# Masked cross-attention and a ternary feed-forward block on one core: exponents begun part by part, a shorter look-ahead, query masks on GpSimd, the third weight loaded and summed late, fillers in the tail

## The chip, the cores and the metric

The kernel runs on one core of a Trainium2 chip. The core has TensorE (PE, with its weight loads shown apart as PEld), VectorE (DVE), ScalarE (ACT), GpSimd (POOL) and SyncE (SP), which here only issues DMAs. DMAs are issued from SP, from ACT and from POOL. The metric is the device time in microseconds (us) of one execution, the median of several runs; lower is better.

## What is computed

The input is x, 8 batches of 128 rows of 256, and a context of the same shape. First x is normalised and used as the queries of a 16-head attention whose keys and values are both the context; then a feed-forward block with quantised activations and ternary weights follows. Cut to what matters:

```
q = layernorm(x);  k = v = ctx_2048                     # 16 heads of 16
ig, fg = concat(q, k, v) @ Wi + bi, concat(q, k, v) @ Wf + bf
log_D = cumsum(log_sigmoid(fg)) differences (lower triangle) + ig
D  = exp(log_D - rowmax(log_D))
C  = (q . k) / sqrt(16) * D
h  = C / (max(|sum C|, exp(-rowmax)) + eps) @ v         # per head, then normalised over its 16 values
x1 = x + h * ln_scale
y  = act_quant(layernorm(x1))                           # 8 bits, scale per token
gate, up = y @ weight_quant(w_gate), y @ weight_quant(w_up)
hidden   = act_quant(hadamard(silu(gate) * up))         # Walsh-Hadamard over 1024
out      = x1 + hidden @ weight_quant(w_down)
```

`weight_quant` divides a weight by the mean of its absolute values, rounds and clips to -1, 0, 1. So each of the three weights (`wf[0]`, `wf[1]`, `wf[2]`, each 128x2048 in float32) needs one sum over all its elements before it can be used. That sum is reduced over the partitions by a matmul with `ones`.

## The kernel before

Every engine has its own program, written out by hand in order, and the programs meet only at semaphores. An engine never takes a later instruction ahead of a waiting one. The batches are `b` = 0 to 7, and the 16 heads of a batch stand in four groups `j` of four heads, so there are 32 groups `n` = 4b + j.

**The exponents.** The matrix log_D - rowmax of a group is made in PSUM by matmuls: a causal mask (line 696) and a product of two thin operands, `glhs` and `grhs` (line 699). These two are filled by DMAs. Their indicator rows come from `indb` (one DMA on SP, line 351), the others from the tile `parts`, which holds the gate terms split into three bfloat16 parts, written by DVE one after the other (line 963). For each part SP issues three row DMAs (line 358) and POOL two (lines 571 and 572): nine on SP and six on POOL. Groups 0 to 3 don't wait for these DMAs: `opening_exponent` (lines 679, 683 and 689) makes them directly from `parts` with one mask, three wide and twelve narrow matmuls each, after all three parts are there. The groups take turns in two PSUM banks, and ACT evacuates each by an exponential into `dt` (`exps`, line 439), eight groups of which can be held.

**The attention loop.** For each batch PE makes `values` (line 717, the product with the values), `scores` of the next batch (line 708, it reads `qblk`, the queries masked per parity of the head), exponents of later batches, and `natural` (line 739, back to rows). ACT copies the product of `values` out (`evacuate`, line 419), runs exponentials, and takes the squares and a copy of the result of `natural` (`square`, lines 429 and 431). DVE multiplies scores and exponentials (`weighted`, line 991), four per batch, and then in `finish` interleaves the head steps of the last batch, the residual and layernorm steps of an earlier one and the token steps of one still earlier. POOL computes a power per head (line 579) and scales with it. In this kernel the loop stands two batches ahead: in the turn of batch b, PE and ACT make the exponents of batch b + 2, the first of the four ahead of `natural` and `square` and three behind. The queries of batches 2 to 7 are masked on ACT in three pairs of instructions (`head_pairs`, line 384), spread over the first turns.

**The weights.** ACT issues all three loads one behind the other. It sums `wf[0]` and `wf[1]` (line 390), DVE sums `wf[2]` (line 1158) behind the multiplications of batch 0. One matmul (`weight_total`, line 762) reduces all three, `weight_scales` on DVE (lines 974 to 978) makes the scales inside batch 2. In later turns ACT rounds a weight (line 395) and floors it (line 402), DVE writes the ternary form (line 983).

**The feed-forward part.** It runs as a pipeline over batches: gate and up products (line 804), silu on ACT (line 474), product and first Hadamard stage on DVE (lines 1090 and 1097), second on POOL (line 612), transposes (line 796), third stage on DVE (line 1108), the last by matmul (line 830), rounding on ACT, transposes of the integers (line 845), and the down product (line 872), then the result on DVE (line 1147) and a DMA out. Ahead of the end, `last_ints_transposed` (lines 852 and 857) and the down products of batches 6 and 7 stand one behind the other on PE.

**Fillers** are matmuls on a constant tile whose result nobody reads. The kernel has 30 at the start, 10 behind the gate products and 6 ahead of the opening exponents (`keep_busy_late`, line 639).

## Time and profile before

| what | us |
|---|---|
| median of 3 runs | 147.69 (147.38 to 149.17) |
| the profiled execution, its own time | 147.79 |
| its span, first to last instruction | 146.0 |
| PE busy | 120.0 (82%) |
| DVE busy | 118.6 (81%) |
| ACT busy | 95.8 (66%) |
| POOL busy | 74.1 (51%) |

The execution's own time is 1.79 us longer than its span. Busy time of an engine says how long it worked, not whether anyone waited for it; for that the profile has the chain of work that ended last and the idle time ahead of each instruction with what ended it. All positions in the text are us from the start of the span. PE's clock is granted at one of two levels, 2.4 GHz (shown as 1.00) or 1.2 GHz (shown as 0.50).

### The profile page before, as it was taken

Reading aid. Unit: us, or ns where it says so; the run is one execution under the profiler, and the core shown is the slowest. Engines: PE = TensorE matmul, PEld = TensorE weight load, DVE = VectorE, ACT = ScalarE, POOL = GpSimd, SP = SyncE. Lnnn points to the kernel's source line nnn. Section 1 sums busy time; section 2 is a strip of 40 time slices with the busy share of each in tenths; the row PEclk is TensorE's granted clock in tenths of the full one; section 3 lists DMA queues with packets and bytes.
Section 4 is the critical chain, followed back from the end, with each engine's and each line's share of the span. In section 5 each row is a group of like instructions: output and inputs, shape, how many; then the busy total and the mean of one; then the engine's idle time right before and its main releaser. Section 6 shows DMA issues by size and latency. Waiting matters only on the chain.

```text
span 146.0 us, 3214 instructions
## 1 busy us (share of the span) xinstructions
PE 120.0 (82%) x1148; PEld 78.8 (54%) x1161; DVE 118.6 (81%) x308; ACT 95.8 (66%) x140; POOL 74.1 (51%) x88
## 2 busy tenths in 40 slices
PE   6999999997889888877875469739499999989682
PEld 2349646661655455544441328338196968779560
DVE  5794391588376899999999999999999999997831
ACT  6603496378878978979387841826609797876940
POOL 7071036010949496977979989925406064270100
PEclk9999999999999999999999757999959999999977
DMA  4999998100000000000000000000010101101012
GB/s 116 378 419 415 361 260 81 27 2 2 4 0 2 4 0 4 0 0 7 2 0 0 0 0 0 4 0 0 0 38 0 36 7 36 36 4 36 0 36 72
DMA packets 3507, 8.73 MB, mean 60 GB/s; under 512 B 824, under 2 KB 2408, under 8 KB 2852
## 3 DMA queue, kind: packets, MB, share of 16 engines
q1 hardware_dynamic: 2724, 4.99, 10.6%
q10 hardware_dynamic: 576, 3.42, 6.9%
q0 software_dynamic: 192, 0.12, 0.6%
q8 instruction: 9, 0.15, 0.4%
q14 instruction: 6, 0.05, 0.1%
HBM read 6.90 MB, written 1.05 MB: 54 GB/s over the span
## 4 chain that ended last, share of the span: by engine, by line
PE 23%; DVE 16%; POOL 5%; ACT 4%; issue 3%; DVEq 0%; ACTq 0%; POOLq 0%
PE pair L804 6%; PE pair L830 6%; PE pair L872 5%; PE pair L796 3%; DVE ftiny L1116 2%; POOL small L579 2%; POOL cmat L612 2%; ACT wf L501 1%; PE pair L845 1%; DVE x L1025 1%; DVE cmat L991 1%; DVE dt L1108 1%; DVE pair L1090 1%; DVE cmat L1108 1%; DVE cmat L1097 1%
## 5 line engine op out<-in xcount | busy, mean ns | idle before, releaser
L991 DVE TENSOR_TENSOR cmat<-pair,dt 128x512 f32<-128x512 f32 x32 | 20.4, 685 | 11.1 <-ACT dt L439 6.1
L579 POOL TENSOR_TENSOR small<-small,mhalf 128x16 f32<-128x16 f32 x8 | 24.4, 3048 | 8.9 <-DVE small L1018 8.9
L439 ACT ACTIVATE dt<-pair 128x512 f32<-128x512 f32 x32 | 18.4, 606 | 5.6 <-PE pair L689 3.3
L804 PE MATMUL pair<-wq,xqt 128*128 128x512 bf16 x58 | 16.8, 408 | 4.0 <-ACT wf L474 3.3
L830 PE MATMUL pair<-second,dt 128*128 128x128 f32 x112 | 15.5, 297 | 4.6 <-DVE dt L1108 4.6
L830 PEld LDWEIGHTS pair<-second,dt 128*128 128x128 f32 x112 | 15.1, 210 | 6.4 <-issue 5.8
L612 POOL TENSOR_TENSOR dt<-dt 128x512 f32<-128x512 f32 x8 | 10.2, 1292 | 12.1 <-DVE dt L1097 12.1
L612 POOL TENSOR_TENSOR cmat<-cmat 128x512 f32<-128x512 f32 x8 | 10.5, 1330 | 7.3 <-DVE cmat L1097 7.3
L696 PE MATMUL pair<-cmask,identb 128*128 128x512 bf16 x28 | 10.8, 385 | 3.2 <-ACT dt L439 3.2
L635 PE MATMUL pair<-busy 128*128 128x512 bf16 x39 | 11.7, 470 | 1.5 <-POOL busy L546 1.3
L474 ACT ACTIVATE wf<-pair,gsc 128x512 f32<-128x512 f32 x16 | 11.0, 696 | 2.4 <-PE pair L804 2.4
L739 PE MATMUL pair<-second,hts 128*128 128x72 f32 x64 | 8.7, 279 | 4.1 <-ACT hts L419 3.6
L804 PEld LDWEIGHTS pair<-wq,xqt 128*128 128x128 bf16 x64 | 5.8, 102 | 11.4 <-issue 6.7
L423 ACT COPY xqt<-pair 128x256 bf16<-128x256 bf16 x8 | 3.0, 381 | 13.4 <-PE pair L725 13.4
L739 PEld LDWEIGHTS pair<-second,hts 128*128 128x128 f32 x64 | 7.8, 191 | 5.9 <-ACT hts L419 5.4
L872 PE MATMUL pair<-wq,wf 128*128 128x256 bf16 x64 | 9.4, 299 | 1.0 <-ACT wf L501 1.0
L717 PE MATMUL pair<-cmat,vaug 128*32 128x128 f32 x256 | 9.3, 277 | 0.5 <-DVE cmat L991 0.5
L708 PE MATMUL pair<-qblk,ctxt 32*128 32x256 f32 x128 | 9.2, 400 | 0.3 <-DVE gm L952 0.3
L1108 DVE TENSOR_TENSOR dt<-pair,qt 128x512 f32<-128x512 f32 x14 | 9.0, 684 | 0.1
L501 ACT ACTIVATE wf<-pair 128x1024 bf16<-128x1024 bf16 x7 | 7.2, 1022 | 2.8 <-PE pair L845 2.5
L635 PEld LDWEIGHTS pair<-busy 128*128 128x128 bf16 x40 | 4.5, 116 | 7.9 <-issue 4.1
L717 PEld LDWEIGHTS pair<-cmat,vaug 128*32 128x32 f32 x256 | 6.3, 109 | 4.5 <-DVE cmat L991 2.2
(138 smaller groups left out, 284.2 us busy)
## 6 DMA issues: line engine op xcount, KB each, us to landing
vaug<-ctx_in_dram SPq DMA_DIRECT2D x1, 1095.5 KB, 9.9
x<-x_in_dram SPq DMA_DIRECT2D x2, 512.0 KB, 5.6
ctxt<-ctxt_in_dram SPq DMA_DIRECT2D x1, 1024.0 KB, 8.2
wf<-wg_in_dram ACTq DMA_DIRECT2D x1, 1024.0 KB, 5.8
...
```

What stands on the lines that cost most here:

```text
L439: nc.scalar.activation(dt_[:, n % (2 * NJ), :], expo_bank[n % 2][:, :], ACT.Exp).then_inc(exp_ok, 1)
L474: nc.scalar.activation(sg[:, b % 2, 512 * hf:512 * hf + 512], gate_at(b, hf)[:, :], ACT.Silu, scale=gsc[:, b:b + 1]).then_inc(silu_ok, 1)
L579: nc.gpsimd.tensor_tensor(small[:, u, 7, :], small[:, u, 4, :], mhalf[:, :], ALU.pow).then_inc(hfac_ok, 1)
L612: nc.gpsimd.tensor_tensor(to[:, m, :, :], src[:, 0, :, :], src[:, 1, :, :], op).then_inc(bf2_ok, 1)
L635: nc.tensor.matmul(bank[1][:, :], busy[:, 0:P], busy[:, :], start=True, stop=True)
L717: last = nc.tensor.matmul(pvt[VW * h:VW * h + VW, S * j:S * j + S], vaug[:, AW * (NH * b + HG * j + h):AW * (NH * b + HG * j + h) + VW], c ...
L739: last = nc.tensor.matmul(bank[7][:, HG * NW * j:HG * NW * (j + 1)], hts[:, P * j:P * j + P], centre, start=True, stop=True)
L804: last = nc.tensor.matmul(to[:, :], xqt[:, b, c, :], wq[n][:, I * c + 512 * hf:I * c + 512 * hf + 512], start=(c == 0), stop=(c == EC - 1))
L830: last = nc.tensor.matmul(had_at(b)[:, P * k:P * k + P], spread_at(b)[:, P * k:P * k + P], had[:, :], start=True, stop=True)
L872: last = nc.tensor.matmul(down_at(b), lhs[:, P * k:P * k + P], wq[2][:, E * k:E * k + E], start=(i == 0), stop=(i == IC - 1))
L991: nc.vector.tensor_tensor(cmat[:, j, :], qk_bank[j][:, :], dt_[:, (NJ * b + j) % (2 * NJ), :], ALU.mult).then_inc(c_ok, 1)
L1108: nc.vector.tensor_tensor(to[:, m, :, :], even, odd_at(b).rearrange("p (a n) -> p a n", n=P), op).then_inc(it_ok, 1)
```

## The change

Six things are changed together.

1. The opening exponents. The six fillers ahead of them are gone. The masks of groups 0 and 1 go in first, then group 0 takes each of the three parts as soon as that part is written. Groups 1, 2 and 3 follow whole.
2. The look-ahead. In the turn of batch b, PE and ACT make groups 2 and 3 of batch b + 1 ahead of `natural` and `square`, and groups 0 and 1 of batch b + 2 behind them. The lead is 1.5 batches where it was 2. The opening of the loop changes with it.
3. The query masks of batches 2 to 7 are made by POOL (`masked_queries`), for batches 2 to 5 ahead of the operation on `enm`, for 6 and 7 behind it.
4. The rows. Of four head rows per part SP now issues two where it issued three, POOL two where it issued one: six DMAs on SP, nine on POOL.
5. The third weight. Its load moves from ACT's queue, where it followed the other two, to SP behind the row DMAs. Its sum moves from DVE in batch 0 to ACT ahead of the last `evacuate`. It gets a matmul (`down_total`) and scales (`down_scale`) of its own; the product of the two means is no longer made, and `out_scale` on POOL multiplies by the third mean instead. `weight_scales` moves from within batch 2 to behind its four multiplications.
6. The tail. PE gets 8 fillers ahead of the transposes of batch 6, 2 ahead of the last ones and 3 ahead of the last two down products.

```diff
+def ahead(b, n):
+
+    return min(NJ * b + n, B * NJ)
 
...
@@ -354,9 +357,10 @@
             sp.wait_ge(pool_const, 3)
             for n in range(3):
                 sp.wait_ge(parts_ok, n + 1)
-                for h in range(HG - 1):
+                for h in range(HG // 2):
                     sp.dma_start(glhs[HG * n + h:HG * n + h + 1, :, :],
                                  parts[h:P:HG, n, 0, :]).then_inc(rows_in, 16)
+            sp.dma_start(wf[2][:, :], wd_h).then_inc(wf_in[2], 16)
             for b in range(B):
                 sp.wait_ge(outb_ok, b + 1)
                 sp.dma_start(out_h[:, b, :], outb[:, b % 2, :]).then_inc(out_done[b % 2], 16)
...
-            for n, w_h in enumerate((wg_h, wu_h, wd_h)):
+            for n, w_h in enumerate((wg_h, wu_h)):
                 act.dma_start(wf[n][:, :], w_h).then_inc(wf_in[n], 16)
...
-                nc.scalar.activation(wneg[:, :], wf[n][:, :], ACT.Abs, accum_out=wsum[:, n:n + 1]
+                nc.scalar.activation((wq[2] if n == 2 else wneg)[:, :], wf[n][:, :], ACT.Abs, accum_out=wsum[:, n:n + 1]
...
             def round_weight(n):
-                act.wait_ge(wscale_ok, 1)
+                act.wait_ge(wscale_ok, 2 if n == 2 else 1)
```

ACT, the opening and the attention loop:

```diff
-            def exps(b, j):
-                n = NJ * b + j
+            def exps(n):
...
-            for j in range(NJ):
-                exps(0, j)
+            for n in range(NJ):
+                exps(n)
...
             evacuate(0)
-            head_pairs(2, 4)
-            exps(1, 0)
+            for n in range(ahead(1, 0), ahead(2, 0)):
+                exps(n)
             square(0)
...
+            for n in range(ahead(2, 0), ahead(2, 2)):
+                exps(n)
             for b in range(1, LAST):
                 evacuate(b)
-                if b + 2 < B:
-                    exps(b + 2, 0)
+                for n in range(ahead(b + 1, 2), ahead(b + 2, 0)):
+                    exps(n)
                 square(b)
-                if b + 2 < B:
-                    for j in range(1, NJ):
-                        exps(b + 2, j)
-                if b == 1:
-                    head_pairs(6, 8)
-                elif b < LAST - 1:
+                for n in range(ahead(b + 2, 0), ahead(b + 2, 2)):
+                    exps(n)
+                if 1 < b < LAST - 1:
                     n = (b - 2) // 2
                     (floor_weight if b % 2 else round_weight)(n)
+            abs_sum(2)
             evacuate(LAST)
```

POOL:

```diff
             for n in range(3):
                 pool.wait_ge(parts_ok, n + 1)
-                pool.dma_start(glhs[HG * n + HG - 1:HG * n + HG, :, :], parts[HG - 1:P:HG, n, 0, :]).then_inc(soft_in, 16)
+                for h in range(HG // 2, HG):
+                    pool.dma_start(glhs[HG * n + h:HG * n + h + 1, :, :], parts[h:P:HG, n, 0, :]).then_inc(soft_in, 16)
                 pool.dma_start(grhs[12 + n:13 + n, :, :].rearrange("o g w -> o (g w)"),
                                parts[:, n, 1, :]).then_inc(soft_in, 16)
+
+            def masked_queries(lo):
+                for par in range(PAR):
+                    nc.gpsimd.tensor_scalar(qblk[:, lo:lo + 2, :, par, :].rearrange("p b c s -> p c b s"),
+                                            qt[:, :, lo:lo + 2, :], mask[:, par:par + 1], None, ALU.mult
+                                            ).then_inc(qmask_ok, 1)
...
+            pool.wait_ge(qt_ok, 3)
+            pool.wait_ge(qtd_ok, 1)
+            masked_queries(2)
+            masked_queries(4)
             pool.wait_ge(enm_ok, 1)
             nc.gpsimd.tensor_scalar(enme[:, :, :], enm[:, :, :], EPS_M, SQUARABLE, ALU.add, ALU.min).then_inc(enme_ok, 1)
+            masked_queries(6)
...
+                if b == 0:
+                    pool.wait_ge(wmean_ok, 2)
+                nc.gpsimd.tensor_scalar(ft[:, 4:5], ft[:, 1:2], osc[:, b:b + 1], wmean[:, 2:3], ALU.mult, ALU.mult
+                                        ).then_inc(oscale_ok, 1)
```

PE, the opening, the loop, the sum of the third weight and the tail:

```diff
+                if b < 2:
+                    pe.wait_ge(q_ok, PAR)
+                else:
+                    pe.wait_ge(qmask_ok, PAR * (b // 2))
...
-            keep_busy_late(6)
-            pe.wait_ge(parts_ok, 3)
-            for j in range(NJ):
-                opening_exponent(j)
+            opening_mask(0)
+            opening_mask(1)
+            for n in range(3):
+                pe.wait_ge(parts_ok, n + 1)
+                last = opening_part(0, n)
+            last.then_inc(expo_ok, 1)
+            for n in range(3):
+                last = opening_part(1, n)
+            last.then_inc(expo_ok, 1)
+            for j in range(2, NJ):
+                pe.wait_ge(exp_ok, j - 1)
+                opening_mask(j)
+                for n in range(3):
+                    last = opening_part(j, n)
+                last.then_inc(expo_ok, 1)
...
+                nc.tensor.matmul(bank[7][:, 0:2], ones[:, :], wsum[:, 0:2], start=True, stop=True).then_inc(wtot_ok, 1)
+
+            def down_total():
+                pe.wait_ge(wabs_ok, 3)
+                pe.wait_ge(hts_ok, B)
+                nc.tensor.matmul(pvt[:, 0:1], ones[:, :], wsum[:, 2:3], start=True, stop=True).then_inc(wtot_ok, 1)
...
-            pe.wait_ge(rows_in, 16 * 3 * (HG - 1))
-            pe.wait_ge(soft_in, 16 * 3 * 2)
-            exponent(NJ)
+            pe.wait_ge(rows_in, 16 * 3 * (HG // 2))
+            pe.wait_ge(soft_in, 16 * 3 * (HG // 2 + 1))
+            for n in range(ahead(1, 0), ahead(2, 0)):
+                exponent(n)
             natural(0)
-            for n in range(NJ + 1, 3 * NJ):
+            for n in range(ahead(2, 0), ahead(2, 2)):
                 exponent(n)
...
-                if b + 2 < B:
-                    exponent(NJ * (b + 2))
+                for n in range(ahead(b + 1, 2), ahead(b + 2, 0)):
+                    exponent(n)
                 if b == 1:
                     weight_total()
                 natural(b)
-                if b + 2 < B:
-                    for j in range(1, NJ):
-                        exponent(NJ * (b + 2) + j)
+                for n in range(ahead(b + 2, 0), ahead(b + 2, 2)):
+                    exponent(n)
...
             natural(LAST)
+            down_total()
             for hf in range(2):
...
                         pe.wait_ge(hn_ok, B)
+                        pe.wait_ge(wmean_ok, 2)
...
+            pe.wait_ge(it_ok, 2 * B)
+            keep_busy_tail(8, pair[1])
             ints_transposed(LAST - 1)
+            keep_busy_tail(2, pair[1])
             last_ints_transposed()
+            pe.wait_ge(hq_ok, LAST)
+            keep_busy_tail(3, pair[3])
             down(LAST - 1)
             down(LAST)
```

with, on PE,

```diff
+            def opening_mask(j):
+                nc.tensor.matmul(expo_bank[j % 2][:, :], identb[:, :],
                                  cmask[:, :].rearrange("p (o s) -> p o s", o=1).to_broadcast([P, HG, S]),
                                  start=True, stop=False)
...
+            def opening_part(j, n):
+                to = expo_bank[j % 2]
+                nc.tensor.matmul(to[:, :], parts[:, n, 0, :],
+                                 identb[:, HG * j:HG * j + HG].rearrange("p (h o) -> p h o", o=1)
+                                 .to_broadcast([P, HG, S]), start=False, stop=False)
+                for h in range(HG):
+                    row = HG * j + h
+                    last = nc.tensor.matmul(to[:, S * h:S * h + S],
+                                            identb[:, row:row + 1].to_broadcast([P, P]),
+                                            parts[:, n, 1, :], start=False, stop=(n == 2 and h == HG - 1))
+                return last
...
+            def keep_busy_tail(count, to):
+                for _ in range(count):
+                    nc.tensor.matmul(to[:, 0:512], busy[:, 0:P], busy[:, :], start=True, stop=True)
```

DVE:

```diff
+                nc.vector.reciprocal(wscale[:, 0:2], wmean[:, 0:2]).then_inc(wscale_ok, 1)
+
+            def down_scale():
+                dve.wait_ge(wtot_ok, 2)
+                nc.vector.tensor_scalar(wmean[:, 2:3], pvt[:, 0:1], 1.0 / (E * I), EPS_Q, ALU.mult, ALU.max
+                                        ).then_inc(wmean_ok, 1)
+                dve.wait_ge(wmean_ok, 2)
+                nc.vector.reciprocal(wscale[:, 2:3], wmean[:, 2:3]).then_inc(wscale_ok, 1)
...
-                    if b == 0:
-                        dve.wait_ge(wprod_ok, 1)
-                    nc.vector.tensor_scalar(osc[:, b:b + 1], ti[:, 1:2], wprod[:, 0:1], None, ALU.mult
-                                            ).then_inc(yk_ok, 1)
+                    nc.vector.tensor_scalar(osc[:, b:b + 1], ti[:, 1:2], wmean[:, 1:2], 1.0 / (QB * 32.0),
+                                            ALU.mult, ALU.mult).then_inc(yk_ok, 1)
...
@@ -1151,12 +1190,8 @@
             for b in range(B):
                 for j in range(NJ):
                     weighted(b, j)
-                    if b == 2 and j == 0:
-                        weight_scales()
-                if b == 0:
-                    dve.wait_ge(wf_in[2], 16)
-                    nc.vector.tensor_reduce(wsum[:, 2:3], wf[2][:, :], AX.X, ALU.add, apply_absolute_value=True
-                                            ).then_inc(wabsd_ok, 1)
+                if b == 2:
+                    weight_scales()
                 finish(b - 1, b - 3, b - 4)
...
             finish(head=B - 1)
+            down_scale()
             product(1)
```

How this moves the instructions, at the three places that matter below. On PE ahead of and in the opening exponents, from the `scores` of batch 0 on (`busy` is the fillers' tile, `cmask,identb` the mask, `identb,parts` and `parts,identb` the wide and narrow matmuls of a part), before:

```order
L708 MATMUL pair<-qblk,ctxt 128x256 x8
L639 MATMUL pair<-busy 128x512 x6
L679 MATMUL pair<-cmask,identb 128x512
L683 MATMUL pair<-identb,parts 128x512 x3
L689 MATMUL pair<-parts,identb 128x128 x12
```

and now:

```order
L718 MATMUL pair<-qblk,ctxt 128x256 x8
L685 MATMUL pair<-cmask,identb 128x512 x2
L691 MATMUL pair<-identb,parts 128x512
L696 MATMUL pair<-parts,identb 128x128 x4
L691 MATMUL pair<-identb,parts 128x512
L696 MATMUL pair<-parts,identb 128x128 x4
```

The fillers are gone and each part has its own piece of work that needs no other part. On ACT from `enm` to the second `evacuate` (`qblk` is the masked queries, `dt` an exponential, `hts` the `evacuate`, `hsq` and `hn` the `square`), before:

```order
L444 ACTIVATE enm<-pair 128x128
L419 COPY hts<-pair 128x512
L384 ACTIVATE qblk<-qt,first 128x2x2x128 x2
L439 ACTIVATE dt<-pair 128x512
L429 ACTIVATE hsq<-pair 128x256
L431 COPY hn<-pair 128x288
L439 ACTIVATE dt<-pair 128x512 x7
L384 ACTIVATE qblk<-qt,first 128x2x2x128 x2
L419 COPY hts<-pair 128x512
```

and now:

```order
L447 ACTIVATE enm<-pair 128x128
L423 COPY hts<-pair 128x512
L442 ACTIVATE dt<-pair 128x512 x4
L433 ACTIVATE hsq<-pair 128x256
L435 COPY hn<-pair 128x288
L442 ACTIVATE dt<-pair 128x512 x2
L423 COPY hts<-pair 128x512
```

Between the first and the second `evacuate` stand six exponentials where eight stood, and no masked queries. On PE in the tail, from the down product of batch 5 on, before:

```order
L872 MATMUL pair<-wq,wf 128x256 x8
L845 MATMUL pair<-identb,wf 128x128 x8
L852 MATMUL pair<-identb,wf 128x128 x4
L857 MATMUL pair<-identb,wf 128x128 x4
L872 MATMUL pair<-wq,wf 128x256 x16
```

and now:

```order
L901 MATMUL pair<-wq,wf 128x256 x8
L757 MATMUL pair<-busy 128x512 x8
L874 MATMUL pair<-identb,wf 128x128 x8
L757 MATMUL pair<-busy 128x512 x2
L881 MATMUL pair<-identb,wf 128x128 x4
L886 MATMUL pair<-identb,wf 128x128 x4
L757 MATMUL pair<-busy 128x512 x3
L901 MATMUL pair<-wq,wf 128x256 x16
```

Thirteen fillers now stand ahead of work that the end of the kernel waits for.

## Rows read from the trace of the kernel before

**Rows 1.** The page, busy time, share and instructions of each engine.

```profile
PE 120.0 (82%) x1148; PEld 78.8 (54%) x1161; DVE 118.6 (81%) x308; ACT 95.8 (66%) x140; POOL 74.1 (51%) x88
```

**Rows 2.** Busy time by stretch: span, busy and instruction count per engine, then PEclk, DMA share, GB/s.

```profile
60.00:70.00 10.00, 7.66 (x117) 4.83 (x116) 9.93 (x41) 8.50 (x13) 7.92 (x11) 1.00 0.01 2
90.00:100.00 10.00, 6.51 (x55) 5.06 (x54) 9.83 (x25) 4.54 (x7) 5.33 (x7) 1.00 0.01 2
110.00:120.00 10.00, 9.83 (x75) 7.17 (x76) 9.72 (x25) 8.80 (x13) 4.50 (x6) 1.00 0.04 15
```

**Rows 3.** Timeline of the opening: start, duration, engine, instruction, idle before and its releaser.

```profile
21.01 1.91 ACT L390 ACTIVATE wneg<-wf 128x2048 bf16<-128x2048 f32 x1
21.72 0.10 PEld L679 LDWEIGHTS pair<-cmask,identb 128*128 128x128 bf16 x1 [0.49 <-DVE parts L963]
...
23.27 0.38 PE L679 MATMUL pair<-cmask,identb 128*128 128x512 bf16 x1
...
28.09 0.60 ACT L439 ACTIVATE dt<-pair 128x512 f32<-128x512 f32 x1 [0.94 <-PE pair L689]
...
30.91 0.39 PE L696 MATMUL pair<-cmask,identb 128*128 128x512 bf16 x1
```

**Rows 4.** The same timeline, DMA issues of the rows and POOL's next operation.

```profile
20.16 8.85 SPq L358 DMA_DIRECT2D glhs<-parts  x9
...
20.73 0.79 POOL L571 DMA_DIRECT2D glhs<-parts  x1 [9.16 <-DVE parts L963]
...
23.66 0.56 POOL L572 DMA_DIRECT2D grhs<-parts  x1
28.95 0.66 POOL L600 TENSOR_SCALAR enme<-enm 128x128 f32<-128x128 f32 x1 [4.74 <-ACT enm L444]
```

**Rows 5.** Line 572, POOL's three `grhs` DMAs, issue to landing.

```profile
DMA to landing us min/median/max: 4.8/4.8/5.8
```

**Rows 6.** Timeline of the attention loop, batches 0 to 4.

```profile
30.45 1.34 ACT L384 ACTIVATE qblk<-qt,first 128x512 f32<-128x512 f32 x2
...
43.80 1.15 PE L708 MATMUL pair<-qblk,ctxt 32*128 32x256 f32 x16
...
45.02 2.48 DVE L991 TENSOR_TENSOR cmat<-pair,dt 128x512 f32<-128x512 f32 x4 [2.21 <-PE pair L708]
...
53.19 0.18 DVE L1004 SCALAR_TENSOR_TENSOR small<-hn,enme 128x16 f32<-128x16 f32 x1 [0.32 <-ACT hsq L429]
...
54.79 1.99 ACT L402 ACTIVATE wneg<-wf,low 128x2048 bf16<-128x2048 f32 x1
...
56.69 0.57 ACT L419 COPY hts<-pair 128x512 f32<-128x512 f32 x1
...
57.15 0.61 ACT L439 ACTIVATE dt<-pair 128x512 f32<-128x512 f32 x1
57.31 0.97 PEld L739 LDWEIGHTS pair<-second,hts 128*128 128x128 f32 x8 [0.92 <-ACT hts L419]
...
58.46 0.38 ACT L429 ACTIVATE hsq<-pair 128x256 f32<-128x256 f32 x1 [0.70 <-PE pair L739]
...
59.02 1.10 ACT L439 ACTIVATE dt<-pair 128x512 f32<-128x512 f32 x2
```

**Rows 7.** Timeline, the scales of the weights on DVE and the multiplications behind them.

```profile
39.60 0.16 DVE L974 TENSOR_SCALAR wmean<-pair 128x3 f32<-128x3 f32 x1
...
39.98 1.88 DVE L991 TENSOR_TENSOR cmat<-pair,dt 128x512 f32<-128x512 f32 x3
```

**Rows 8.** Timeline, the `evacuate` of the last batch on ACT.

```profile
73.56 0.59 ACT L419 COPY hts<-pair 128x512 f32<-128x512 f32 x1 [1.48 <-PE pair L717]
```

**Rows 9.** The chain that ended last, one piece: start, duration, engine, line.

```profile
105.77 3.43 PE pair L830 x16
```

**Rows 10.** Timeline of the tail on PE and ACT.

```profile
135.81 1.04 PE L872 MATMUL pair<-wq,wf 128*128 128x256 bf16 x8
...
137.71 0.61 PE L845 MATMUL pair<-identb,wf 128*128 128x128 bf16 x8 [0.86 <-ACT wf L495]
...
138.80 1.00 ACT L501 ACTIVATE wf<-pair 128x1024 bf16<-128x1024 bf16 x1
...
139.95 3.17 PE L872 MATMUL pair<-wq,wf 128*128 128x256 bf16 x16 [0.60 <-ACT wf L501]
```

37 lines of the change are left out of this document (2 added, 35 removed).

## The prediction, made blind

> **What bounds the kernel now.** I read the busy times first, then the same by stretch, then the timeline at the places where the stretches differ. Over the whole span PE and DVE are nearly equal, 82% and 81% [rows 1], which names no bound. By stretch DVE works 9.93 of 10 us from 60 to 70 and 9.83 from 90 to 100, with PE at 7.66 and 6.51; from 110 to 120 PE leads with 9.83 against 9.72 [rows 2]. So there are four regimes: an opening, an attention loop in which DVE still waits, a stretch in which DVE is never free, and a last one held by PE. The border between the second and the third is 53.19, where DVE idles a last 0.32 us for ACT's square [rows 6]. From there to about 105 DVE's work is a fixed sum: an edit ahead of 53.19 is worth what it moves that point, and one behind it counts where it adds to or takes from DVE. At 105.77 the chain goes over to PE [rows 9], which starts there on DVE's third stage, so a head start is passed on.
>
> **The opening.** PE waits for the third part, starts at 21.72, and a group costs 1.55 us (21.72 to 23.27) [rows 3]. Split by parts, a group is one mask of some 0.22 and three parts of some 0.44. With the masks and parts 0 and 1 of group 0 done while DVE still writes, that group needs one part behind 21.72 and is ready near 22.2. ACT isn't: its sum of `wf[1]` runs from 21.01 to 22.92 [rows 3] and a read of the accumulator follows, so the first exponential starts at 23.05. It ends at 23.65, which lets group 2 start; two groups of 1.55 bring the last to 26.75 and its exponential to 26.8, against 28.09 [rows 3]. That is 1.25 us, and values and scores of PE follow it: PE would be ready for group 4 at 30.91 - 1.25 = 29.66 [rows 3]. The six fillers taken out stood in time in which PE waited; their place is partly filled by the masks, and I price them at nothing. If the clock fell to 1.2 GHz there, the opening groups would take up to 6 us more; PE works without a gap of 1 us around them, so I leave that out.
>
> **The rows: what is late next.** Group 4 needs all the row DMAs. SP's nine took 8.85 us to issue, to 29.01 [rows 4]; six are finished with two thirds of that, at 26.1 at the latest. POOL's six start at 20.73 and the sixth at 23.66 [rows 4], about 0.55 apart; three more put the last one at 25.3. Its kind landed 4.8 to 5.8 us after issue [rows 5]: 30.1 to 31.1. The lower end of what it can cost is nothing, if it lands by 29.66 because the first two weights are through by then; the upper end is 31.1. I take 30.1, the median, as the third weight's 1 MB is issued by SP near 24 to 26 and runs over the same DMA engines just then. Call X the time at which PE starts group 4: X = 30.1, so of the opening's 1.25 us only 0.8 is left.
>
> **The loop up to 53.19,** counted from X with these spacings [rows 6]: mask to exponential 0.77 (30.91 to 31.68 in the same timeline), exponentials 0.55 apart, `evacuate` to `natural` 0.62, `natural` to square 1.15, square to the second exponential behind it 0.56 + 0.55, scores to multiplication 1.22 (43.80 to 45.02), round or floor to `evacuate` 1.90 (54.79 to 56.69). Groups 4 to 7 go in pairs of 1.3 us and end at X + 3.2; `natural(0)` and its square take to X + 4.2; groups 8 and 9 to X + 5.35; the `evacuate` of batch 1 follows at X + 5.5 with no masked queries (1.34 us a pair [rows 6]) ahead of it. Groups 10 and 11 end at X + 8.35 and batch 2's last multiplication at X + 9.3. Here is an added wait: `weight_scales` now comes behind that multiplication, and `natural(1)` can't overwrite the bank before it, so it starts at X + 9.7. Behind it on PE stand groups 12 and 13 and `values(2)`; on ACT the square and two exponentials. Scores of batch 3 start at X + 12.6 and DVE multiplies at X + 13.8, which is 43.9 against 45.02 [rows 6]. From there ACT needs for a turn 0.46 + 3 x 0.55 + 0.56 + 0.5 + 1.9 = 5.1 us with a round or floor. Before it also waited 0.70 us for `natural` in each turn, behind only one exponential [rows 6]; two cover that. So ACT stops being the bound: `evacuate(3)` at X + 19.35, square of batch 3 at X + 21.15, DVE's head step at X + 21.85, that is 51.95 against 53.19. **Gain 1.2 us.** It falls by 1 us for each us of X.
>
> **Masks on POOL.** Not in the trace in this form. Bounds for one instruction of 512 elements: 0.6 us, as little as POOL's operation on 128 elements takes (0.66 [rows 4]), and 2.0, if all but 0.2 of that grew with size. Four take 2.4 to 8 us from 25.9 on, to 28.3 at best and 33.9 at worst; the scores of batch 2 need the first two at X + 5.4 = 35.5, and DVE's head step needs `enme` at X + 4.2 = 34.3. POOL idled 4.74 us ahead of that operation [rows 4]. Price nothing, 0.3 at the upper end.
>
> **The third weight.** DVE's sum stood in time in which it waited for exponentials, so its removal gives nothing. ACT's sum costs 1.91 + 0.19 = 2.1 us [rows 3] ahead of the last `evacuate`, where ACT idled 1.48 [rows 8]; as ACT is now also relieved ahead of it, it is done near 71.5 and the `evacuate` is wanted at 72.3. Price nothing, 0.6 if ACT hasn't gained. `down_scale` is new work for DVE in the full stretch: 0.38 us for the old scales with one operation more (39.60 to 39.98 [rows 7]), **loss 0.35**. ACT's rounding of the third weight now waits for it, behind which stand the odd chunks of batch 0; that starts at 79.6 as before and ends about when PE has those chunks. The small matmul falls into PE's free time.
>
> **The tail.** Before, `restored(6)` on ACT starts at 138.80, transposes on PE at 137.71 to 138.32, and the last 16 matmuls take 3.17 us where 8 took 1.04 [rows 10]: PE ran them at 1.2 GHz after a stretch with three waits. Fillers pace 0.215 us each at 2.4 GHz: 8 from 136.7 end at 138.4, so the transposes end at 139.05 and `restored(6)` starts 0.27 late, at 139.07. Two more fillers and the last transposes keep PE to 139.9, three more to 140.5; ACT is done at 140.1. So the down products start 0.55 late but take 2.0 for 3.17: **gain 0.6.** Its bounds are a loss of 0.55, if the old clock drop would not have stood there anyway, and a gain of 1.1.
>
> **Sum.** 1.2 - 0.35 + 0.6 = 1.45 us. The profiled execution took 147.79, 1.79 beyond its span and 0.10 above the median of 147.69. 147.79 - 1.45 = 146.34; I say 146.3, 1% below the median.
>
> **Rivals.**
> - *POOL's queue is quick.* The last row lands before 29.66 and PE sets X. For it: 1 MB less is in the DMA queues while most of the rows are issued. Against: none of these DMAs landed in under 4.8 us [rows 5]. X falls by 0.44: 145.9. The Trainium skill ("DMA: Bandwidth & Descriptors", on the anatomy of a GpSimd DMA) has a fixed cost of about 2.0 us plus bytes over 436 GB/s. By that page, an estimate, the last 32 KB row would be there at 27.4, before PE is ready, and the outcome would be this rival's; the trace disagrees so far, with 4.8 to 5.8 us [rows 5].
> - *POOL's queue decides, and the result is slower.* Nine DMAs behind one another on POOL, with the third weight's stream over the same engines: without the gain of the tail the break-even is X = 30.95, with it X = 31.55, 6.3 us after the last issue, when the worst took 5.8 [rows 5]. If each of the three added DMAs cost 0.9 us instead of 0.55 and landing 6.5, X is 32.8 and the time 149.0.
> - *The fillers cost what they give.* The clock's drop in the old tail was an accident of that execution; then the tail loses 0.55: 147.5.
> - *The head start is lost on the way*: ACT's late rounding of the third weight, or a lower clock while PE is on the path between 80 and 105, takes up 1 us: 147.3.
> - *The two stretches at 1.2 GHz in the feed-forward part don't return* (one is at 105.77, 3.43 us for what takes 1.95 in the same view [rows 9]). DVE was full beside them, so that gives about 1 us and not 2: with the sum, 145.3, and with a quick queue 144.9.
>
> **How the numbers follow.** My forecast with POOL's queue at its median 0.40, the quick queue 0.20, the slow queue 0.08, the fillers 0.12, the lost head start 0.10, the clock 0.10. The likeliest case's own range is 145.5 to 147.2, from 0.5 us of error in the count along the loop. For 8 in 10 the range goes from 144.5, the clock case with a quick queue and 0.4 to spare, to 148.2, half way into the slow queue. A change of 2% is 2.95 us, and about that is what a measurement of this kernel can tell from none: 144.74 and 150.64. Only the clock case with a quick queue comes near the first, and with the errors of the count I give what lies below it 0.12; the slow queue seldom above the second, 0.03; 0.85 stay between.
>
> **What would show it.** Last opening exponential near 26.8. Group 4's mask near 30.1, released by a landing row and not by PE. `natural(1)` waiting for the scales. DVE's last wait for a square near 52, POOL's masks done before 34, ACT's sum done before `values(7)`. The two last down products at 2.0 us, started about 0.5 us later against the end of `rounded(6)`. It is wrong if X is off by over 1 us, or if DVE finds a new wait between 53 and 100.

## The result, and the profile after

The changed kernel took **150.63 us** (median of 4 runs, 150.02 to 155.89), the kernel before 147.58 (4 runs); the ratio is 1.020 with an interval of 1.015 to 1.025. So it is slower beyond noise; whether by a full 2% the interval leaves open. I had said 146.3, with 8 chances in 10 for 144.5 to 148.2. The sign is wrong. The profiled execution took 150.02 us with a span of 148.2. Some executions take some per cent longer at a lower granted clock (155.89 here, with a mean of 0.889 where the others have 0.943 to 0.965); the medians and ranges in this text count them, the ratios leave them out, with one exception that is told at its run.

The page of the changed kernel: busy time by engine, the granted clock in 40 slices, the chain that ended last, and two DMA issues with their time to landing. The first line answers to [rows 1].

```profile
PE 120.6 (81%) x1155; PEld 80.4 (54%) x1170; DVE 116.3 (78%) x308; ACT 94.2 (64%) x136; POOL 86.5 (58%) x97
...
PEclk9999999689995999999999999997799999999999
...
DMA wf<-wu_in_dram 9%; PE pair L859 6%; DMA ctxt<-ctxt_in_dram 5%; DVE cmat L1032 5%; PE pair L749 5%; DVE dt L1147 3%; DVE cmat L1136 3%; PE pair L901 3%; PE pair L718 3%; PE pair L703 3%; PE pair L727 3%; DVE pair L1129 3%; ACT dt L442 2%
...
wf<-wu_in_dram ACTq DMA_DIRECT2D x1, 1024.0 KB, 13.9
wf<-wd_in_dram SPq DMA_DIRECT2D x1, 1024.0 KB, 5.1
```

DVE is 2.3 us less busy than before (its sum of the third weight is gone), and the time is longer all the same. A weight's load stands first in the chain. That is `wf[1]`, the second weight: issued at 10.10 it landed 13.9 us later, at 24.0. In the kernel before the same load, issued on the same queue, landed after 10.1. SP issues the third weight at 25.72, when the second is there, so it is not the moved load itself that holds it up.

The opening, on ACT and PE. It answers to [rows 3].

```profile
18.57 1.90 ACT L394 ACTIVATE wneg<-wf 128x2048 bf16<-128x2048 f32 x1
...
24.01 1.91 ACT L394 ACTIVATE wneg<-wf 128x2048 bf16<-128x2048 f32 x1 [3.45 <-DMA wf<-wu_in_dram]
...
25.92 1.06 ACT L442 ACTIVATE dt<-pair 128x512 f32<-128x512 f32 x2
29.32 0.60 ACT L442 ACTIVATE dt<-pair 128x512 f32<-128x512 f32 x1 [2.33 <-PE pair L696]
31.48 0.60 ACT L442 ACTIVATE dt<-pair 128x512 f32<-128x512 f32 x1 [1.57 <-PE pair L696]
```

```profile
22.90 0.39 PE L696 MATMUL pair<-parts,identb 128*128 128x128 bf16 x4
26.55 0.39 PE L685 MATMUL pair<-cmask,identb 128*128 128x512 bf16 x1 [3.26 <-ACT dt L442]
...
29.07 0.63 PE L685 MATMUL pair<-cmask,identb 128*128 128x512 bf16 x1
```

ACT works in order: the sum of `wf[1]` stands ahead of the opening exponentials, so they wait for a weight that they don't need. PE had two groups ready by 23.3 and then stood still for 3.26 us; when it went on it was soon at half the clock, a mask taking 0.63 us instead of 0.39. Busy time by stretch, changed kernel (span, then busy per engine, PEclk, DMA share, GB/s):

```profile
26.00:28.00 2.00, 1.45 (x9) 0.94 (x10) 1.29 (x2) 0.98 (x3) 2.00 (x2) 0.76 0.43 102
28.00:30.00 2.00, 2.00 (x12) 1.16 (x11) 0.06 (x1) 0.60 (x1) 2.00 (x2) 0.50 1.02 426
...
44.00:46.00 2.00, 2.00 (x8) 0.67 (x6) 0.73 (x4) 1.27 (x3) 0.29 (x1) 0.53 0.00 0
```

The clock was granted at 0.50 from 28 to 30, that is 1.2 GHz, and again near 44 to 48, behind the 1.69 us in which `natural(1)` waits for the scales:

```profile
34.30 0.82 PE L703 MATMUL pair<-cmask,identb 128*128 128x512 bf16 x2
...
43.25 1.17 PE L749 MATMUL pair<-second,hts 128*128 128x72 f32 x8 [1.69 <-DVE wmean L1010]
44.22 0.63 PE L703 MATMUL pair<-cmask,identb 128*128 128x512 bf16 x1
```

The full stretch of DVE then begins at

```profile
56.74 0.18 DVE L1045 SCALAR_TENSOR_TENSOR small<-hn,enme 128x16 f32<-128x16 f32 x1
```

Group 4 starts at 34.30 for 30.91 [rows 3]; DVE's head step of batch 3 comes at 56.74 for 53.19 [rows 6]. From there on the changed kernel is the faster one. The tail answers to [rows 10]:

```profile
138.20 0.67 DVE L1160 TENSOR_REDUCE ftiny<-pair 128x1 f32<-128x512 f32 x1
...
139.95 1.67 PE L757 MATMUL pair<-busy 128*128 128x512 bf16 x7
...
143.43 1.91 PE L901 MATMUL pair<-wq,wf 128*128 128x256 bf16 x16
...
145.38 0.48 DVE L1186 SCALAR_TENSOR_TENSOR outb<-pair,ftiny,x 128x256 f32<-128x256 f32 x1 [0.39 <-PE pair L901]
```

From DVE's maximum over the first half of the last batch to its last result the changed kernel takes 7.18 us. The kernel before took 8.00, by the rows of its own trace:

```profile
135.16 0.67 DVE L1121 TENSOR_REDUCE ftiny<-pair 128x1 f32<-128x512 f32 x1
...
143.16 0.48 DVE L1147 SCALAR_TENSOR_TENSOR outb<-pair,ftiny,x 128x256 f32<-128x256 f32 x1 [1.22 <-PE pair L872]
```

**A ledger for all runs.** The start of the opening shifts by up to 1 us between executions, so I measure from ACT's first weight sum (18.57 here) and cut at four points: group 4 on PE, DVE's head step of batch 3, DVE's maximum, DVE's last result. Each figure is a difference of two starts, in us; the names are those of the experiments below, each one profiled execution.

| kernel | sum to group 4 | to head step | to maximum | to end | all |
|---|---|---|---|---|---|
| before | 11.98 | 22.28 | 81.97 | 8.00 | 124.23 |
| changed | 15.73 | 22.44 | 81.46 | 7.18 | 126.81 |
| keep_warm | 13.98 | 22.44 | 81.46 | 7.18 | 125.06 |
| weight_only | 14.04 | 22.28 | 82.04 | 6.74 | 125.10 |
| wd_act | 12.72 | 20.81 | 82.97 | 7.18 | 123.68 |
| sum_late | 10.63 | 22.44 | 81.43 | 7.18 | 121.68 |
| sum_late_again | 10.63 | 20.83 | 81.63 | 7.18 | 120.27 |
| sum_late_no_fill | 10.64 | 20.82 | 81.63 | 8.37 | 121.46 |
| sum_late_wd_act | 11.34 | 20.81 | 83.02 | 7.19 | 122.36 |
| sum_late_old_loop | 10.63 | 22.72 | 81.91 | 7.18 | 122.44 |
| opening_only | 12.51 | 22.27 | 82.58 | 8.02 | 125.38 |
| before_sum_late | 12.03 | 22.65 | 82.32 | 6.74 | 123.74 |

The whole loss of the change, and more, is in the first column: 3.75 us.

### The profile page after: what moved, and what is told of

The parts are those of the page before. It is cut to its first block, busy times and chain, and to the rows that moved or that the text cites. A ratio compares the mean times of both kernels' runs of the same rounds, so it can differ in the third digit from the quotient of the medians.

```text
span 148.2 us, 3236 instructions
## 1 busy us (share of the span) xinstructions
PE 120.6 (81%) x1155; PEld 80.4 (54%) x1170; DVE 116.3 (78%) x308; ACT 94.2 (64%) x136; POOL 86.5 (58%) x97
## 4 chain that ended last, share of the span: by engine, by line
PE 34%; DVE 29%; DMA 15%; issue 10%; ACT 7%; POOL 1%; another core or an unknown queue 1%; SPq 1%; ACTq 0%; DVEq 0%
DMA wf<-wu_in_dram 9%; PE pair L859 6%; DMA ctxt<-ctxt_in_dram 5%; DVE cmat L1032 5%; PE pair L749 5%; DVE dt L1147 3%; DVE cmat L1136 3%; PE pair L901 3%; PE pair L718 3%; PE pair L703 3%; PE pair L727 3%; DVE pair L1129 3%; ACT dt L442 2%; DVE ftiny L1155 2%; PE pair L757 2%
## 5 line engine op out<-in xcount | busy, mean ns | idle before, releaser
L442 ACT ACTIVATE dt<-pair 128x512 f32<-128x512 f32 x32 | 17.8, 607 | 8.4 <-PE pair L696 3.9
L859 PE MATMUL pair<-second,dt 128*128 128x128 f32 x112 | 14.9, 289 | 5.3 <-DVE dt L1147 5.3
L833 PE MATMUL pair<-wq,xqt 128*128 128x512 bf16 x58 | 15.3, 378 | 4.7 <-ACT wf L471 3.6
L859 PEld LDWEIGHTS pair<-second,dt 128*128 128x128 f32 x112 | 14.0, 198 | 7.6 <-issue 7.2
L727 PE MATMUL pair<-cmat,vaug 128*32 128x128 f32 x256 | 11.2, 294 | 2.9 <-DVE cmat L1032 2.9
L575 POOL TENSOR_SCALAR qblk<-qt,first 128x512 f32<-128x512 f32 x6 | 9.3, 1562 | 0.1
L569 POOL DMA_DIRECT2D glhs<-parts x6 | 3.4, 572 | 9.0 <-DVE parts L999 9.0
## 6 DMA issues: line engine op xcount, KB each, us to landing
wf<-wu_in_dram ACTq DMA_DIRECT2D x1, 1024.0 KB, 13.9
```

The costliest lines, as they stand in the source:

```text
L442: nc.scalar.activation(dt_[:, n % (2 * NJ), :], expo_bank[n % 2][:, :], ACT.Exp).then_inc(exp_ok, 1)
L727: last = nc.tensor.matmul(pvt[VW * h:VW * h + VW, S * j:S * j + S], vaug[:, AW * (NH * b + HG * j + h):AW * (NH * b + HG * j + h) + VW], c ...
L833: last = nc.tensor.matmul(to[:, :], xqt[:, b, c, :], wq[n][:, I * c + 512 * hf:I * c + 512 * hf + 512], start=(c == 0), stop=(c == EC - 1))
L859: last = nc.tensor.matmul(had_at(b)[:, P * k:P * k + P], spread_at(b)[:, P * k:P * k + P], had[:, :], start=True, stop=True)
```

## Experiments

The runs were made on several chips, each beside the kernel before, and a ratio is always to the kernel before on the same chip. A median of few runs can stand far above the profiled execution; verdicts rest on the ratios and on the ledger.

**wd_act: the third weight back on ACT's queue.**

```diff
-            for n, w_h in enumerate((wg_h, wu_h)):
+            for n, w_h in enumerate((wg_h, wu_h, wd_h)):
...
-            sp.dma_start(wf[2][:, :], wd_h).then_inc(wf_in[2], 16)
```

> The changed kernel with one DMA put back: the third weight is issued on ACT's queue behind the second, not on SP's behind the rows; its late sum on ACT and all else stay. Theory (the second weight lands late because it is now the last load of its queue, and ACT's sum of it stands ahead of the opening exponentials): the load lands near 20.7 again, the sum of wf[1] starts near 20.8 instead of 24.01, the first exponential near 23.1 and the fourth near 27, PE's idle of 3.26 us is gone and the clock stays at 1.00 from 26 to 32, group 4 starts at 29.7 to 31 instead of 34.30: 146.5 us (145.5 to 147.5). Rival A (the new order of opening and loop is itself the loss: shorter look-ahead, scales ahead of natural(1), masks on POOL): DVE's head step of batch 3 stays near 56.7 and the time at 150. Rival B (the lateness of the second weight is chance, not the queue's order): it lands as often at 24 as before.

Profiled execution 146.25 us, median of 4 runs 150.13 (146.25 to 151.77), no ratio. The second weight landed after 10.0 us, and the sum waited 0.20; the profiled time is in my range of 145.5 to 147.5. What I had not counted on is behind that:

```profile
20.12 1.91 ACT L393 ACTIVATE wneg<-wf 128x2048 bf16<-128x2048 f32 x1 [0.20 <-DMA wf<-wu_in_dram]
...
22.03 1.25 ACT L441 ACTIVATE dt<-pair 128x512 f32<-128x512 f32 x2
...
25.94 0.60 ACT L441 ACTIVATE dt<-pair 128x512 f32<-128x512 f32 x1 [0.94 <-PE pair L695]
```

```profile
30.65 0.38 PE L702 MATMUL pair<-cmask,identb 128*128 128x512 bf16 x1 [1.83 <-DMA grhs<-parts]
```

The fourth exponential is at 25.94, and then PE waits 1.83 us for a row. So moving the load cured one thing, the rows, and broke another, the second weight. POOL's row DMAs took a median 4.9 and 5.3 us to land here, and 2.8 and 2.6 in the changed kernel:

```profile
glhs<-parts POOLq DMA_DIRECT2D x6, 8.0 KB, 2.8
grhs<-parts POOLq DMA_DIRECT2D x3, 32.0 KB, 2.6
```

**sum_late: ACT's second sum behind the opening exponentials.**

```diff
             abs_sum(0)
-            abs_sum(1)
...
                                  scale=-1.0).then_inc(enm_ok, 1)
+            abs_sum(1)
             evacuate(0)
```

> The changed kernel with ACT's sum of the second weight moved behind the opening exponentials and enm, ahead of evacuate(0); the third weight's load stays on SP behind the rows. Theory: the second weight still lands near 24, but nobody waits for it. The first exponential starts when group 0 is ready, near 22.3, the fourth near 26.5, PE has no idle of 3 us there, group 4 starts at 29.4 to 30.5: 146.2 us (145.2 to 147.3). The sum's 2.1 us fall into the time in which ACT waited 1.10 us for evacuate(0), so evacuate(0) may come up to 1 us late; weight_total needs it only some 15 us later. Rival A (the order itself is the loss): 150. Rival B (the clock's fall in the opening is what costs, and comes from another idle stretch of PE): clock at 0.5 near 27 to 31 all the same, 148 to 149.

144.61 us (median of 4), ratio 0.989 (0.973 to 1.005). The profiled execution took 144.48 us, less than my 145.2, and group 4 came at 28.80 for my 29.4 to 30.5. The load still took 13.2 us to land, and nobody waited for it. That interval still holds 1. Run again:

> The kernel of the run sum_late once more (ACT's sum of the second weight behind the opening exponentials, third weight on SP), with more rounds, as the control of this call. Theory: DVE's head step of batch 3 near 51.2 again and 1.5% to 2.5% less than the kernel before, whose head step was at 53.19 and whose tail took 0.82 us more. Rival (the 144.6 us were that chip's mood): ratio 0.99 to 1.00.

144.17 us against 147.47 on the same chip, **ratio 0.977 (0.972 to 0.981)**: about 2% faster than the kernel before, by moving one line of the changed kernel. (The four shortest of its six executions have a mean of 143.83 us, the six shortest of the kernel before's eleven one of 146.65; that pair gives 0.981.) ACT's opening in that run:

```profile
22.10 0.60 ACT L441 ACTIVATE dt<-pair 128x512 f32<-128x512 f32 x1 [1.45 <-PE pair L696]
23.42 0.60 ACT L441 ACTIVATE dt<-pair 128x512 f32<-128x512 f32 x1 [0.72 <-PE pair L696]
24.95 0.60 ACT L441 ACTIVATE dt<-pair 128x512 f32<-128x512 f32 x1 [0.94 <-PE pair L696]
26.48 0.60 ACT L441 ACTIVATE dt<-pair 128x512 f32<-128x512 f32 x1 [0.94 <-PE pair L696]
...
27.13 1.91 ACT L394 ACTIVATE wneg<-wf 128x2048 bf16<-128x2048 f32 x1
...
29.94 1.08 ACT L441 ACTIVATE dt<-pair 128x512 f32<-128x512 f32 x2 [0.32 <-PE pair L706]
```

Every exponential is now released by PE. The theory stands, and rival A with it falls: the order of opening and loop is no loss. The 50.1 for the head step was 1 us better than expected, as the clock stayed up between 38 and 42 in this execution and fell in the first one (column two of the ledger, 20.83 and 22.44 with the same kernel). PE's wait in `natural(1)` was the same 1.69 us in both, here

```profile
38.25 1.08 PE L749 MATMUL pair<-second,hts 128*128 128x72 f32 x8 [1.69 <-DVE wmean L1010]
```

so this wait doesn't decide alone whether the clock falls behind it.

**keep_warm: the wait kept, the clock held.** Twelve matmuls on PE ahead of opening group 2.

```diff
+            for _ in range(12):
+                nc.tensor.matmul(pvt[:, :], busy[:, 0:P], busy[:, :], start=True, stop=True)
             for j in range(2, NJ):
                 pe.wait_ge(exp_ok, j - 1)
```

> The changed kernel with twelve matmuls of 128 x 512 that nothing reads, between the second and the third opening group on PE, where it idled 3.26 us. The wait for the second weight stays. Theory: the exponentials start at 25.9 as before, but PE's groups 2 and 3 run at 2.4 GHz, 1.55 us each instead of about 2.2, so the fourth exponential starts near 29.0 to 29.5 instead of 31.48 and group 4 near 32: about 2 us of the loss come back, 148.5 us (147.8 to 149.3). If the clock were the whole loss: 146.5. If the clock were no part of it: 150.

Profiled execution 147.74 us, median 150.75 (147.74 to 153.0), no ratio. The profiled time is just below my 147.8 to 149.3. Against the changed kernel the first column falls from 15.73 to 13.98, and the other columns are the same to the hundredth. The PE rows:

```profile
22.59 2.75 PE L774 MATMUL pair<-busy 128*128 128x512 bf16 x12
25.92 0.39 PE L685 MATMUL pair<-cmask,identb 128*128 128x512 bf16 x1 [0.58 <-ACT dt L442]
...
27.46 0.38 PE L685 MATMUL pair<-cmask,identb 128*128 128x512 bf16 x1
```

A group takes 1.54 us (25.92 to 27.46) where the changed kernel needed 2.52 (26.55 to 29.07). So the clock is **1.75 us** of the 3.75 (0.09 of it is that the second sum began 5.35 us after the first here and 5.44 in the changed kernel), and the wait itself, against the kernel before, 13.98 - 11.98 = **2.0 us**.

**weight_only: the third weight's part alone, on the kernel before.** Its edits are the lines on `wd_h`, `abs_sum(2)`, `down_total`, `down_scale` and the scale on POOL.

> The kernel before with the third weight's part of the change alone: load on SP behind the rows, sum on ACT ahead of the last evacuate, separate matmul and down_scale, the scale taken in on POOL; the opening, the look-ahead, the masks on ACT, the rows 3 to 1 and the tail as before. Theory (the moved load is the cause): the second weight lands near 24 instead of 20.7, the first opening exponential at 25.9 instead of 23.47, DVE's head step of batch 3 some 2.5 to 3.5 us later than 53.19, and down_scale adds 0.35: 150.5 us (149.5 to 151.5). Rival A (opening and loop are the loss): 148 us, the second weight's sum at 21.0 as before.

149.53 us (median of 4), ratio 1.015 (0.993 to 1.036). The sum waited as in the changed kernel:

```profile
23.51 1.91 ACT L388 ACTIVATE wneg<-wf 128x2048 bf16<-128x2048 f32 x1 [3.42 <-DMA wf<-wu_in_dram]
...
25.42 1.06 ACT L437 ACTIVATE dt<-pair 128x512 f32<-128x512 f32 x2
...
29.34 0.60 ACT L437 ACTIVATE dt<-pair 128x512 f32<-128x512 f32 x1 [0.94 <-PE pair L691]
```

The wait of 2.06 us is there (14.04 against 11.98) without a line of the new opening. The clock's fall is not: in the old opening, with its six fillers, PE is at work till later and idles only 1.91 us for the first exponential, where it idled 3.26 in the changed kernel:

```profile
26.05 0.39 PE L681 MATMUL pair<-cmask,identb 128*128 128x512 bf16 x1 [1.91 <-ACT dt L437]
```

The extra 1.75 us thus come from the two parts together: the faster PE is through early and stands still while ACT waits. (Whether the fillers or the order of the parts makes the difference was not run by itself.) My expectation of 149.5 to 151.5 was too high: the two shortest executions took 147.84 and 148.13, and only the two long ones bring the median into the range. I had put the delay at 2.5 to 3.5 us, it was 2.06, and the tail of the profiled execution happened to run at full clock (6.74 for 8.00). The ratio's interval holds 1, so it is the wait, and not the time, that this run shows.

**indb_late: why is the second weight late?** The changed kernel with `grhs<-indb` (384 KB, on SP's queue) behind the rows.

> The changed kernel with the DMA grhs<-indb (384 KB in packets of 1 KB, on SP's queue, issued at 11.44) issued only behind the row DMAs, ahead of the third weight. Group 4 needs it, so the time is no measure; the landing of the second weight is. Theory (that DMA holds up the last load of ACT's queue on some of the engines): the second weight lands at 18 to 20.7 instead of 24.0, the sum of wf[1] starts behind the sum of wf[0] without a wait, and the first exponential near 22.5 to 23. Rival (the last megabyte of any queue simply comes slowly): it lands at 23 to 24 again.

One execution, 150.05 us, with group 4 waiting for `grhs<-indb` until 32.66. The second weight landed after **8.9 us**, its sum ran from 20.57 without a wait, and the DMA traffic of 18 to 20 us is, first in this kernel, then in the changed one:

```profile
18.00:20.00 2.00, 1.73 (x20) 0.89 (x18) 1.83 (x6) 2.00 (x2) 0.00 (x0) 1.00 0.01 4
```

```profile
18.00:20.00 2.00, 1.73 (x20) 0.92 (x19) 1.83 (x6) 2.00 (x3) 0.00 (x0) 1.00 0.80 92
```

In the changed kernel the DMA engines are busy for 80% of that time and move 92 GB/s; with that DMA away they are idle. So `grhs<-indb` makes the last part of ACT's queue slow. In the kernel before the last part was the third weight (16.4 us to landing), and the slow stretch lies later, in its time:

```profile
22.00:24.00 2.00, 2.00 (x20) 1.29 (x19) 0.00 (x0) 1.55 (x3) 2.00 (x5) 1.00 0.88 85
```

DVE was in no hurry for the third weight; take it away and the last part is the second. That two queues share the engines fits what the Trainium skill states ("DMA: Bandwidth & Descriptors", Queues, rings and completion order): each DMA engine takes turns between the queues with work for it, packet by packet. That the slowness sits at the end of the queue is measured. Why a megabyte behind it let the second weight land sooner (10.1 against 13.9), and which engines carry the slow part, is not shown here.

**sum_late_no_fill: the price of the tail's fillers.** The thirteen fillers of sum_late taken out.

> The kernel of sum_late without the thirteen fillers in the tail (8, 2 and 3). Everything to the last hidden_scale is the same. Theory, the price put on them in the prediction (a gain of 0.6, bounds -0.55 to +1.1): the sixteen last down products take about 3.2 us instead of 1.91 and start 0.44 earlier, so the stretch from DVE's maximum of the first half to its last result takes 8.0 us instead of 7.18, 0.8 us more in all. Rival (the clock's drop in the old tail was an accident of one execution): 0.4 to 0.5 us less.

Ratio 0.983 (0.977 to 0.990), against 0.977 with them; the intervals overlap. In the profile they are worth 1.19 us (8.37 to 7.18): sixteen matmuls at 1.2 GHz, started 0.43 earlier behind DVE's maximum.

```profile
136.59 3.53 PE L901 MATMUL pair<-wq,wf 128*128 128x256 bf16 x16 [0.60 <-ACT wf L498]
```

But the last column has three values without fillers: 8.0, 8.4, and 6.74 in weight_only and before_sum_late, where the clock did not fall there. So the rival "the fillers cost what they give" is right in some executions: they cost 0.44 there, and save 0.8 to 1.2 in the others.

**sum_late_wd_act: is the moved load worth anything, once nobody waits for the second weight?**

> The kernel of sum_late with the third weight's load back on ACT's queue behind the second. Theory: the load that comes last in ACT's queue bears the slow packets, so the second weight lands near 20.1 again, which is worth nothing now, as nobody waits for it in the opening; the third lands near 27, and the rows, which are in the queues with it, later: group 4 starts at 30.4 to 30.9 behind the landing of the last row as in wd_act (30.65, released by grhs<-parts), against 28.80: head step of batch 3 at about 52 to 53, 0.7 to 1.9 us slower than sum_late. Rival (the rows' landing in wd_act came from something else): group 4 at 28.8 and the time of sum_late.

Ratio 1.011 (1.004 to 1.018). Group 4 waits for a row again:

```profile
30.25 0.38 PE L702 MATMUL pair<-cmask,identb 128*128 128x512 bf16 x1 [0.63 <-DMA glhs<-parts]
```

That is 0.71 us in column one. Another 1.39 are in column three, where PE ran at 1.2 GHz from 82 to 90 (busy time by stretch, this kernel, then sum_late_again):

```profile
84.00:86.00 2.00, 2.00 (x6) 0.61 (x6) 1.97 (x7) 0.69 (x1) 1.59 (x4) 0.50 0.00 0
86.00:88.00 2.00, 2.00 (x10) 1.91 (x9) 1.97 (x4) 0.00 (x0) 2.00 (x1) 0.50 0.00 0
88.00:90.00 2.00, 2.00 (x16) 1.99 (x16) 1.23 (x3) 0.17 (x1) 1.84 (x4) 0.71 0.00 0
```

```profile
88.00:90.00 2.00, 1.07 (x7) 0.37 (x5) 1.93 (x4) 1.57 (x3) 2.00 (x3) 1.00 0.00 0
```

The two profiles differ by 2.09 us; the ratios differ by 3.4%, about 5 us, and this is the exception to what was said of the ratios under the result: the four executions took 145.92 (the profiled one), 148.2, 149.39 and 152.49 us, and 1.011 is what the middle two give. The profiled one alone is 2.1 us above the 143.83 of sum_late_again, which fits the ledger, and 0.5% below the 146.65 of the kernel before. So the moved load is worth about 2 us here; that the kernel is slower than the kernel before is not shown.

**opening_only, loop_only, before_sum_late: the parts alone, on the kernel before.** The first has the exponents part by part and the rows half and half; the second the look-ahead, the masks on POOL and the later scales; the third only the moved line of sum_late. The tail's fillers were not run alone on the kernel before.

> The kernel before with the opening exponents part by part, no fillers there, and the rows half on SP, half on POOL; loop, weights and tail as before, so the third weight stays on ACT's queue. Theory: the second weight lands near 20.7, the sum of it ends at 22.9, exponentials from 23.05 to 26.8 as the prediction had it; but the third weight's megabyte is in the queues with the rows, and group 4 waits for the last of them until 30.2 to 30.7 as in wd_act (30.65): the gain is 0.2 to 0.7 us. Rival A (the opening's own order costs, by PE's idle and the clock): clock below 1.00 near 27 and fourth exponential behind 28.1. Rival B (rows not late without the moved load): group 4 near 29.6, 1.3 us gained.

> The kernel before with the shorter look-ahead, the masks of queries 2 to 7 on POOL and the scales of the weights behind all four multiplications of batch 2; opening, rows, weights and tail as before. The prediction's count gives DVE's head step of batch 3 at X + 21.85 where the kernel before had 22.28 (30.91 to 53.19), and the later traces showed X + 20.8 (29.29 to 50.12) at an undisturbed clock. With X at 30.9 as before: head step at 51.7 to 52.8, 0.4 to 1.5 us less in the profiled execution. Rival (the wait of natural(1) for the scales, or masks on POOL, eats it): head step at 53.2 or later, no gain.

> The kernel before with ACT's sum of the second weight moved behind the opening exponentials and enm, nothing else. It tells whether that move is a gain by itself or only takes away what the moved load costs. Theory: here the exponentials are released by PE (23.47) and not by the sum, which ended at 22.92, so nothing is gained in the opening; the sum's 2.1 us then lie where ACT waited 1.11 us for evacuate(0), and masks and exponentials behind it come 0.8 us later: head step of batch 3 at 53.2 to 54.0, time the same to 0.8 us more. Rival: it gains here as well, 1 us or more.

Ratios 1.001 (0.997 to 1.005), 1.000 (0.996 to 1.003) and 1.003 (0.999 to 1.007): none of them differs from 1 beyond noise. In opening_only the fourth exponential is at 26.37, within half a microsecond of my 26.8, and group 4 waits for a row until 30.59; counted from ACT's first sum that is no sooner than in the kernel before (12.51 for 11.98):

```profile
30.59 0.38 PE L692 MATMUL pair<-cmask,identb 128*128 128x512 bf16 x1 [1.35 <-DMA grhs<-parts]
```

In loop_only the head step was at 53.13, 22.39 behind group 4 (30.74), with the clock down from 41 to 45; my 51.7 to 52.8 missed. Its profiled execution took 151.66 us, with PE at 1.2 GHz from 72 to 85 as well, where the ten others took 145.75 to 147.58, so it is not in the ledger. before_sum_late met its expectation of no change.

**sum_late_old_loop: is the loop's part worth anything, once the rows are early?**

> The kernel of sum_late with the loop of the kernel before: look-ahead of two batches, all masks of queries on ACT, scales of the weights behind the first multiplication of batch 2. Opening, rows, third weight, late sum and fillers as in sum_late. It tells what the loop's part is worth once the rows come early. Theory (the loop needs early rows, and early rows need the moved load; alone it was hidden): group 4 near 29.3 to 29.5 as in sum_late, but ACT now has the sum (2.1 us) and a pair of masks (1.34 us) ahead of the exponential of group 4, and a turn of 5.7 us instead of 5.2: DVE's head step of batch 3 at 52.0 to 53.0 instead of 50.12, so 1.5 to 2.5 us more than sum_late and a ratio to the kernel before of 0.985 to 0.995. Rival (the loop's part is worth nothing here either, the opening's and tail's do it all): head step near 50.5, ratio 0.975 to 0.98.

Ratio 0.991 (0.987 to 0.994), against 0.977 for sum_late_again with the new loop: the intervals are apart, and the loop's part is worth 1.4%, about 2 us (1.0% with the 0.981 above; the two ratios are from different chips). My range of 0.985 to 0.995 was met. The ledger has the same: 22.72 against 20.83. Alone it was worth nothing. My reason for that, that the loop needs early rows, doesn't hold: in wd_act and sum_late_wd_act a row came late and the second column is 20.81 all the same. The clock fits better. With the new loop the column is 20.81 to 20.83 in the executions in which PE kept 2.4 GHz behind `natural(1)`, and 22.39 to 22.44 in those in which it fell (the first sum_late, the changed kernel, keep_warm, loop_only); with the old loop it is 22.27 to 22.72.

## Why the prediction was wrong

**The opening: the step that failed.** I let the sum of `wf[1]` run from 21.01 to 22.92 as before, as if the load ahead of it could not move. I had priced the third weight by its sums and its scale, and asked of its load only whether it would disturb the rows. The load that it leaves behind in ACT's queue became the last one, and landed 3.8 us later (13.9 for 10.1). First exponential 25.92 for 23.05, group 4 at 34.30 for 30.1.

**"If the clock fell ... I leave that out"** failed with it. My reason was that PE has no gap of 1 us there; with ACT late it had one of 3.26. Of the 3.75 us in column one, 1.75 is the clock (keep_warm).

**The rows: wrong, and a rival had them right.** I had the last row bound group 4 at 30.1, by 4.8 us of landing [rows 5], with the quick queue as a rival. Without the third weight in the queues POOL's DMAs landed after a median of 2.3 to 3.0 us (2.6 and 2.8 in the changed kernel), and in sum_late group 4 waits for no DMA: it starts 10.63 behind the first sum, where the rival's 29.66 is 10.73. The rival was right, with its reason, and I had given it 0.20. The Trainium skill ("DMA: Bandwidth & Descriptors", Anatomy of one DMA) has a fixed cost of about 2.0 us plus bytes over 436 GB/s for a GpSimd DMA. An estimate by it, 2.1 us for 32 KB, is nearer to these medians than to the 4.5 to 5.9 us of the runs with the third weight in ACT's queue.

**The loop.** I counted X + 21.85. It was 22.44 with the clock down and 20.81 to 20.83 with it up; so with an undisturbed clock I had counted 1.0 us too much; the wait of `natural(1)` for the scales was as foreseen. ACT's turn of 5.1 us was 5.2. What I hadn't foreseen is that PE's clock can fall behind this wait, in one execution and not in another, and that this returns the whole gain.

**Masks, third sum, `down_scale`: right.** A mask took 1.56 us on POOL, between my 0.6 and 2.0, the first four from 25.49 to 31.69, and nobody waited. ACT's sum ran from 74.05, and the last `evacuate` still waited 1.08 for PE:

```profile
74.05 1.93 ACT L394 ACTIVATE wq<-wf 128x2048 bf16<-128x2048 f32 x1
...
77.15 0.58 ACT L423 COPY hts<-pair 128x512 f32<-128x512 f32 x1 [1.08 <-PE pair L727]
```

`down_scale` took 0.30 us of DVE (83.78 to 84.08) for my 0.35.

**The tail: right where the clock falls.** I had a gain of 0.6, from products of 2.0 instead of 3.17 that start 0.55 later. Measured 0.82: 1.91, and 0.44 later. Against an execution like that of weight_only (6.74) it would be a loss of 0.44, near my rival's 0.55; that the profile of the kernel before was not such a one is in part luck.

**The clock rival** (0.10) holds in part. Column three falls by 0.51 though `down_scale` is added. The kernel before ran PE at 1.2 GHz from 82 to 90 and from 106 to 110, the changed one only from 102 to 106. Between sum_late_wd_act, which has the long stretch, and sum_late_again, which hasn't, column three differs by 1.39 us. Why it is there in some of the kernels and not in the others stays open: of the kernels in the ledger, weight_only and all that load the third weight on ACT's queue have it, the others don't.

**The sum.** Loss at group 4 against the forecast 4.20, after it 0.59, gained up to the maximum 0.86, in the tail 0.22: 146.34 + 4.20 + 0.59 - 0.86 - 0.22 = 150.05, for 150.02 measured. The 4.20 is a difference of two positions: counted from ACT's first sum the loss is 4.56, and the changed kernel's opening happened to begin 0.36 sooner (18.57 for 18.93). The rival that was missing is one sentence: a load taken out of a queue changes the landing of what stays in it.
